# Nine states' products u times B as matmuls with a diagonal, and the low parts of the experts' weights on GpSimd

### What does this kernel compute?

```python
def mamba(x):                                 # x [L, 256], after a layer norm
    xc, z = split(rmsnorm(x) @ in_proj_w.T)
    xc = silu(causal_conv4(xc) + conv_b)
    delta, Bm, Cm = split(xc @ x_proj_w.T)    # ranks 64, 16, 16
    delta = softplus(delta @ dt_proj_w.T + dt_proj_b)
    deltaA = exp(delta[..., None] * -exp(A_log))            # [L, 256, 16 states]
    BX = (delta * xc)[..., None] * Bm[:, None, :]           # u times B, per state
    hs = scan(h_t = deltaA_t * h_(t-1) + BX_t)
    y = einsum('lhn,ln->lh', hs, Cm) + D * xc
    return x + (y * silu(z)) @ out_proj_w.T

def experts(x):                               # top 2 of 8, every expert computed
    h = einsum('td,edf->etf', x, expert_w) + expert_b
    ...
x = x + mamba(ln(x)); x = x + ffn(ln(x)); x = x + ssd(ln(x)); x = x + ffn(ln(x))
```

### Which lines change?

For nine of the 32 steps (8, 10, 12 to 15 of the first block, 3, 5 and 7 of the second) the product u × B no longer comes from VectorE. TensorE turns u and B so that tokens lie on partitions, and ScalarE copies them to SBUF. For each such step ScalarE makes two 128x128 diagonal matrices with B on the diagonal, and four matmuls with the turned u as the stationary operand write u × B into the step's PSUM bank, which takes the place of the broadcast matmul. In the weight split, ScalarE scales the f32 weights in place after it has written the high part, and GpSimd subtracts, in place of a fused multiply and subtract on VectorE. The points in the queues where these pieces stand move: the scale factors one step later, three of four high parts ahead of softplus, the gate into the middle of step 18, the first output projection one step earlier.

```diff
...
     def high(self, act, j):
         act.wait_ge(self.s_step, 4)
-        self.nc.scalar.activation(self.weights.parts[:, j, 0].rearrange("p k n -> p (k n)"),
-                                  self.whole[:, j].rearrange("p k e n -> p (k e n)"), ACT.Copy,
-                                  scale=self.up[:, 0:1]).then_inc(self.s_hi, 1)
-
-    def low(self, dve, j):
-        dve.wait_ge(self.s_hi, j + 1)
-        self.nc.vector.scalar_tensor_tensor(
+        whole = self.whole[:, j].rearrange("p k e n -> p (k e n)")
+        self.nc.scalar.activation(self.weights.parts[:, j, 0].rearrange("p k n -> p (k n)"), whole, ACT.Copy,
+                                  scale=self.up[:, 0:1])
+        self.nc.scalar.activation(whole, whole, ACT.Copy, scale=self.up[:, 0:1]).then_inc(self.s_hi, 1)
+    def low(self, pool, j):
+        pool.wait_ge(self.s_hi, j + 1)
+        self.nc.gpsimd.tensor_tensor(
             self.weights.parts[:, j, 1].rearrange("p k n -> p (k n)"),
-            self.whole[:, j].rearrange("p k e n -> p (k e n)"), self.up[:, 0:1],
-            self.weights.parts[:, j, 0].rearrange("p k n -> p (k n)"), ALU.mult,
-            ALU.subtract).then_inc(self.weights.split, 1)
+            self.whole[:, j].rearrange("p k e n -> p (k e n)"),
+            self.weights.parts[:, j, 0].rearrange("p k n -> p (k n)"), ALU.subtract).then_inc(self.weights.split, 1)
...
-    HT, XC, CV, Z, DBC, DT = range(6)
+    HT, XC, CV, Z, DBC, DT, BT, UT = range(8)
     WARM_UP = 15
+    BY_PE = (8, 10, 12, 13, 14, 15, NS + 3, NS + 5, NS + 7)
...
+        b_turned = sb("b_turned", [P, 2, TB, 2 * NS])
...
+        u_turned = (g[:].rearrange("p k t -> p (k t)"), y2[:].rearrange("p k t -> p (k t)"))
+        b_diag = hT[:].rearrange("p i (k t) -> p i k t", k=TB)
+        def dve_injects(step):
+            return sum(s not in BY_PE for s in range(step + 1))
+        B_TURNED, U_TURNED, DIAGONAL = range(3)
+        operands = [(B_TURNED, 0), (U_TURNED, 0), (DIAGONAL, 8), (DIAGONAL, 10), (DIAGONAL, 12), (DIAGONAL, 13), (B_TURNED, 1),
+                    (DIAGONAL, 14), (DIAGONAL, 15), (U_TURNED, 1)] + [(DIAGONAL, step) for step in BY_PE if step >= NS]
+        def operand(kind, of):
+            return operands.index((kind, of)) + 1
         front_banks = ({HT: front[0][:], XC: front[1][:], CV: front[0][:], Z: spare[:],
-                        DBC: front[0][:], DT: front[1][:]},
+                        DBC: front[0][:], DT: front[1][:], BT: front[0][:], UT: front[0][:]},
                        {HT: Bps[:, 1].rearrange("p i t -> p (i t)"), XC: mix_bank[:],
-                        CV: turn_bank[:], Z: front[1][:], DBC: front[0][:], DT: front[1][:]})
-        order = [(0, HT), (0, XC), (0, CV), (1, HT), (0, DBC), (0, DT), (1, XC), (0, Z), (1, CV), (1, Z), (1, DBC), (1, DT)]
+                        CV: turn_bank[:], Z: front[1][:], DBC: front[0][:], DT: front[1][:],
+                        BT: spare[:], UT: spare[:]})
+        order = [(0, HT), (0, XC), (0, CV), (1, HT), (0, DBC), (0, DT), (1, XC), (0, Z),
+                 (0, BT), (1, CV), (0, UT), (1, Z), (1, DBC), (1, BT), (1, DT), (1, UT)]
...
                 read_out(0, n)
-                if n == 5:
+                if n == 6:
                     split.take_root(pool)
+                if n == 10:
+                    split.low(pool, 0)
+                if n == 14:
+                    split.low(pool, 1)
             for n in range(NS - 1):
                 read_out(1, n)
+                if n == 1:
+                    split.low(pool, 2)
                 if n == 4:
                     ffn.scales(pool, 0)
+                if n == 6:
+                    split.low(pool, 3)
...
+            def turn_b(h):
+                pe.wait_ge(s_dlow, h + 1)
+                if h == 0:
+                    pe.wait_ge(s_bc3, 1)
+                else:
+                    pe.wait_ge(s_sz, 1)
+                for t in range(TB):
+                    mm = nc.tensor.matmul(bank_of(h, BT)[:, 2 * NS * t:2 * NS * (t + 1)], dlow[R:R + 2 * NS, t * P:(t + 1) * P],
+                                          ident[R:R + 2 * NS, R:R + 2 * NS], start=(t == 0), stop=(t == TB - 1),
+                                          skip_group_check=True)
+                mm.then_inc(s_full, 1)
+            def turn_u(h):
+                pe.wait_ge(s_u, h + 1)
+                pe.wait_ge(s_inj, operand(B_TURNED, h))
+                for t in range(TB):
+                    for k in range(KD):
+                        mm = nc.tensor.transpose(bank_of(h, UT)[:, t * D + k * P:t * D + (k + 1) * P],
+                                                 u[:, h, k, t * P:(t + 1) * P], ident[:])
+                mm.then_inc(s_full, 1)
+            def inject(step):
+                h, n = divmod(step, NS)
+                wait_if(pe, s_scan, step - len(bx) + 1)
+                pe.wait_ge(s_inj, operand(DIAGONAL, step))
+                bank = bx[step % len(bx)]
+                for t in range(TB):
+                    for k in range(KD):
+                        mm = nc.tensor.matmul(bank[:, k, t * P:(t + 1) * P], u_turned[h][:, t * D + k * P:t * D + (k + 1) * P],
+                                              b_diag[:, BY_PE.index(step) % 2, t, :], start=(t == 0 and k == 0),
+                                              stop=(t == TB - 1 and k == KD - 1), skip_group_check=True)
+                mm.then_inc(s_B, 1)
...
                 step = NS * h + n
                 if step > 0 and step + 2 < 2 * NS:
-                    broadcast_B(step + 2)
+                    if step + 2 in BY_PE:
+                        inject(step + 2)
+                    else:
+                        broadcast_B(step + 2)
                 if step >= 2:
                     accumulate(step - 2)
...
-                pe.wait_ge(s_bc3, 1)
+                pe.wait_ge(s_inj, operand(U_TURNED, 0))
...
             broadcast_B(2)
+            turn_b(0)
             convs(1, 0, 3)
-            front_pieces = {0: lambda: convs(1, 3, 5), 1: lambda: convs(1, 5, 7), 2: lambda: convs(1, 7, 8),
-                            3: lambda: (in_proj(1, Z, KD, 0), in_proj(1, Z, KD, 1)), 4: lambda: add_up(),
-                            6: lambda: x_proj(1), 8: lambda: dt_proj(1), 10: lambda: accumulate_skip(0)}
+            front_pieces = {0: lambda: convs(1, 3, 5), 1: lambda: convs(1, 5, 7), 2: lambda: (convs(1, 7, 8), turn_u(0)),
+                            3: lambda: (in_proj(1, Z, KD, 0), in_proj(1, Z, KD, 1)), 5: lambda: add_up(),
+                            6: lambda: x_proj(1), 8: lambda: (turn_b(1), dt_proj(1)), 10: lambda: accumulate_skip(0),
+                            15: lambda: turn_u(1)}
...
-            ffn_pieces = {3: lambda: out_proj(0), 5: lambda: accumulate_skip(1), 6: lambda: (pe.wait_ge(split.s_step, 4), turn_pair(0)),
+            ffn_pieces = {2: lambda: out_proj(0), 5: lambda: accumulate_skip(1), 6: lambda: (pe.wait_ge(split.s_step, 4), turn_pair(0)),
...
+            def take_b(h):
+                act.wait_ge(s_full, full(h, BT))
+                nc.scalar.activation(b_turned[:, h], bank_of(h, BT)[:, 0:TB * 2 * NS].rearrange("p (t n) -> p t n", t=TB),
+                                     ACT.Copy).then_inc(s_inj, 1)
+            def take_u(h):
+                act.wait_ge(s_full, full(h, UT))
+                nc.scalar.activation(u_turned[h], bank_of(h, UT), ACT.Copy).then_inc(s_inj, 1)
+            def diagonal(step):
+                h, n = divmod(step, NS)
+                at = BY_PE.index(step)
+                act.wait_ge(s_inj, operand(B_TURNED, h))
+                if at >= 2:
+                    act.wait_ge(s_B, BY_PE[at - 2] + 1)
+                for t in range(TB):
+                    ins = nc.scalar.activation(b_diag[:, at % 2, t, :], ident[:], ACT.Copy, scale=b_turned[:, h, t, n:n + 1])
+                ins.then_inc(s_inj, 1)
...
-            pieces = {0: lambda: split.square(act, 0), 1: lambda: split.square(act, 1), 2: lambda: split.square(act, 2),
-                      3: lambda: split.square(act, 3), 4: lambda: (take_z(0), take_conv(1), take_z(1)), 7: lambda: take_dlow(1),
-                      9: lambda: split.high(act, 0), 10: lambda: split.high(act, 1), 11: lambda: softplus(1)}
+            act.wait_ge(s_a, 2)
+            pieces = {0: lambda: split.square(act, 0), 1: lambda: split.square(act, 1),
+                      2: lambda: split.square(act, 2), 3: lambda: (split.square(act, 3), take_u(0), diagonal(8)),
+                      4: lambda: (take_z(0), take_conv(1), take_z(1)), 6: lambda: diagonal(10), 7: lambda: take_dlow(1),
+                      8: lambda: diagonal(12), 9: lambda: (diagonal(13), take_b(1), split.high(act, 0)),
+                      10: lambda: (diagonal(14), split.high(act, 1)),
+                      11: lambda: (diagonal(15), split.high(act, 2), softplus(1))}
             for n in range(LEAD):
                 decays(0, n)
+            take_b(0)
             for n in range(NS):
```

(32 more changed lines are left out.)

### Where does the old version spend its time?

One profiled execution on the slowest core, in us unless ns is written; L12 is line 12 of the kernel. 1 busy time (PEld: TensorE's weight loads), 2 busy tenths in 40 slices (PEclk: granted clock), 3 DMA queues, 4 the chain that ended last, 5 costly groups with the idle time before them and its releaser, 6 DMA issues. The chain is left out here.

```text
span 231.2 us, 3661 instructions; the slowest of 8 cores (229.0 to 231.2 us)
## 1 busy us (share of the span) xinstructions
PE 194.9 (84%) x1246; PEld 128.8 (56%) x1246; DVE 176.9 (77%) x409; ACT 115.5 (50%) x217; POOL 94.1 (41%) x138
## 2 busy tenths in 40 slices
PE   7798999866567696889898997879897999997981
PEld 7685786322212262534356555755677999964650
DVE  1265999999999979999889775838999757377442
ACT  8134899991688513542133543549851216224240
POOL 6247247665436424645448351302079300002111
PEclk9999999999656679999999999999999999999998
DMA  4999373220302020200000000000012021000000
GB/s 101 257 262 325 125 233 110 91 95 3 91 0 91 0 91 1 91 0 3 0 0 0 0 4 0 1 0 3 0 17 28 10 28 19 3 0 1 3 23 23
DMA packets 18861, 12.32 MB, mean 53 GB/s; under 512 B 11926, under 2 KB 17562, under 8 KB 18842
## 3 DMA queue, kind: packets, MB, share of 16 engines
q1 hardware_dynamic: 18842, 12.08, 19.0%
HBM read 11.25 MB, written 0.29 MB: 50 GB/s over the span
## 5 line engine op out<-in xcount | busy, mean ns | idle before, releaser
L936 POOL TENSOR_TENSOR shared_region<-shared_region,m_c_sb 128x512 f32<-128x512 f32 x31 | 39.3, 1267 | 17.6 <-DVE shared_region L1384 17.4
L1062 PE MATMUL m_yps<-shared_region,ident 128*128 128x512 f32 x64 | 38.8, 694 | 3.9 <-DVE m_g L1394 3.5
L1234 ACT ACTIVATE shared_region<-m_delta,m_a_neg 128x256 f32<-128x256 f32 x64 | 27.5, 496 | 9.4 <-DVE shared_region L1384 6.9
L1062 PEld LDWEIGHTS m_yps<-shared_region,ident 128*128 128x128 f32 x64 | 14.0, 222 | 8.8 <-issue 5.0
L676 DVE SCALAR_TENSOR_TENSOR f_acc<-f_s,f_gate,f_acc 128x256 f32<-128x256 f32 x30 | 15.0, 500 | 2.5 <-ACT f_s L545 1.5
L545 ACT ACTIVATE f_s<-m_front,scale_back 128x512 f32<-128x512 f32 x12 | 8.2, 687 | 17.0 <-PE m_front L496 17.0
L1384 DVE TENSOR_TENSOR_SCAN shared_region<-shared_region,m_carry,m_Bps 128x256 f32<-128x256 f32 x22 | 15.8, 740 | 0.9
L1052 PE MATMUL m_Bps<-m_bc,m_sel 96*128 96x512 bf16 x22 | 9.4, 437 | 7.7 <-DVE shared_region L1384 7.7
L1373 DVE TENSOR_TENSOR m_Bps<-m_u,m_Bps 128x512 f32<-128x512 f32 x22 | 14.9, 676 | 0.0
L1384 DVE TENSOR_TENSOR_SCAN shared_region<-shared_region,m_Bps 128x256 f32<-128x256 f32 x22 | 14.1, 673 | 0.8
L493 PE MATMUL m_front<-f_parts,f_zh 128*128 128x512 f16 x48 | 14.3, 379 | 0.0
(11 more groups left out here) (406 smaller groups left out, 511.1 us busy)
## 6 DMA issues: line engine op xcount, KB each, us to landing
m_c_sb<-m_c_rows SPq DMA_DIRECT2D x8, 512.0 KB, 4.1
split_whole<-in_L_ffn_expert_w SPq DMA_DIRECT2D x8, 256.0 KB, 5.7
s_w_in<-in_L_attn_b_W_in SPq DMA_DIRECT2D x2, 656.0 KB, 8.0
m_w_conv<-in_L_attn_a_conv_w SPq DMA_DIRECT2D x1, 1024.0 KB, 8.6
x_res<-in_L_attn_a_x SPq DMA_DIRECT2D x2, 256.0 KB, 6.5
m_w_in<-in_L_attn_a_in_proj_w SPq DMA_DIRECT2D x2, 256.0 KB, 5.0
s_w_out<-in_L_attn_b_W_out SPq DMA_DIRECT2D x1, 512.0 KB, 8.2
m_w_out<-in_L_attn_a_out_proj_w SPq DMA_DIRECT2D x1, 256.0 KB, 5.7
```

The lines of the kernel that those rows point to most:

```text
L936: nc.gpsimd.tensor_tensor(hc[:, step % NHC], hs[:, step % NHS], bc_mid(c_sb[:, quad % 2, n % NCQ, :], KD), ALU.mult).then_inc(s_hc, 1)
L1062: nc.tensor.matmul(yps[:].rearrange("p k t -> p (k t)"), ident[:], hc[:, step % NHC].rearrange("p k t -> p (k t)"), start=(n == 0), stop=( ...
L1234: ins = nc.scalar.activation(dA[:, step % NDA, m, :], delta[:, h, m, :], ACT.Exp, scale=a_neg[:, m, n:n + 1])
```

### How long did it take before?

| what | value |
|---|---|
| time, median of 3 runs | 232.95 us (232.52 to 233.55) |
| profiled execution, its own time | 232.97 us |
| its span on the slowest core | 231.2 us |
| busy in the whole span | TensorE 194.9, VectorE 176.9, ScalarE 115.5, GpSimd 94.1 us |
| busy from 50 to 110 us of the span | VectorE 56.75, TensorE 45.74, ScalarE 30.69, GpSimd 29.90 us |
| granted TensorE clock, 57.8 to 69.4 us | 0.57 of full speed |
| second block's softplus on ScalarE | 58.34 to 60.91 us (exponential, a table load of 1.28 us, logarithm) |
| VectorE's wait for the first block's output projection | 1.18 us, ending at 84.21 us |

### What was expected?

VectorE was taken to bound the scan steps, with 10.8 us removable at most. The first half's −1.4 us and the second's 4.4 and some 0.5 us won made −6.3 us with what follows shifting along: 226.6 us, range 222.5 to 230.5.

### Faster or slower?

Run time went down by 2.4%.

The kernel after takes 228.05 us in the median (227.04 to 228.42, 4 runs) against 233.25 us (232.52 to 236.28, 4 runs) before: a ratio of 0.976, 95% interval 0.972 to 0.980 (the two medians alone divide to 0.978). The median span of the eight cores of the profiled execution fell from 230.35 to 225.05 us.

The account below looks back on a forecast made before the run.

Parts of the forecast that it names:

- their 10.8 us: VectorE in the scan steps: nine multiplications at 0.67 us and four low parts at 1.2 us, 10.8 us at most.
- What bounds the scans, and what a removed piece is worth: 32 scan steps: VectorE bounds, busy 56.75 of 60 us; a multiplication is worth about 0.67 us, a low part some 1.2.
- ScalarE's queue takes part of it back: Ahead of the second half's softplus: 8.9 us added against 5.48 idle, softplus about 3.4 us later, step_size near 64.4 us.
- the 1.1 assumed: ScalarE ahead of the second half's softplus: copies of about 1.1 us, part of the 8.9 us added to its queue.
- The products of the first block pay little: First half: nothing gained ahead of step_size, 0.5 us lost, then one low part and one multiplication won: −1.4 us.
- TensorE's added matmuls mostly run while VectorE waits: TensorE: the added matmuls mostly run while VectorE waits for softplus; no size given.
- The second block: Second half: three multiplications and two low parts win 4.4 us, plus some 0.5 us of the output projection wait.
- The wait for the output projection: Second half: some 0.5 of VectorE's 1.18 us wait for the output projection is won.
- GpSimd's low parts fit beside the read-outs: GpSimd: low parts of about 2.5 us each fit beside its 1.27 us a step.
- What follows shifts along: Behind the scans: what follows shifts along with the gain, giving −6.3 us in all.
- its 6.0 us: One-for-one rival for u × B back on VectorE: 9 x 0.67 = 6.0 us come back, 234 us; no chance given.
- the idle 5.48 us: ScalarE ahead of the second half's softplus: idle time that stood there to take up the added 8.9 us.

### Why was the prediction nearly right?

The main cause: the kernel is 2.4% faster, 5.2 us in medians, because nine u × B products and four low parts no longer run on VectorE, which bounded the scan steps. Only part of their 10.8 us came through, above all because ScalarE's queue, longer by what it took over, made VectorE wait 3.37 us for the second block's softplus. Taken alone, as spans of cores at full clock against the kernel before, the low parts bring 4.8 us (230.9 to 226.1) and u × B 3.05 (230.9 to 227.85), both together 6.15 (230.9 to 224.75, the last from another set of runs). With only one of the two moved VectorE never waits for softplus; with both it does. With softplus moved ahead of two of the three high parts, VectorE's wait was gone and the step behind it started 2.3 us earlier, counted from the first scan.

- **What bounds the scans, and what a removed piece is worth** (VectorE; 0.67 us a product, 1.2 us a low part): right. Where only the low parts were moved, step 16, the first of the second block, came 2.45 us earlier (39.84 to 37.39 us behind the first scan), which is two low parts. A product takes rather 0.76 us by the distance of starts (71.10 to the scans at 71.86 us in the kernel before).
- **ScalarE's queue takes part of it back**: right in kind, a little large in size. Softplus was put at 61.8 us and started at 60.92; step_size was put at 64.4 and ran at 63.51. Of these 0.9 us, 0.4 are the three copies, which cost about 0.7 us (0.11, 0.48 and 0.11 by the distances of their starts) instead of the 1.1 assumed, and 0.2 a first scan that came earlier on that core. The gain up to step 16 was forecast as 1.4 us and measured as 2.24, from the first scan (39.83 to 37.59).
- **The products of the first block pay little**: this followed from the forecast, in which that block's gain is used up by ScalarE's queue, and was confirmed. With all nine back on VectorE, step 16 started 0.2 us earlier and not later, and the loss was 1.35 us by core spans.
- **TensorE's added matmuls mostly run while VectorE waits**: they cost VectorE nothing there, but ran earlier. Those for the last two steps of the first block were done by 60.2 us, when the wait had just begun.
- **The second block**: forecast 4.9 us, measured 4.30 on the slowest cores (from step 16 to the last read-out 41.11 us before and 36.81 after) and 4.6 in the medians of the eight. The wait for the output projection went in full, 1.18 us instead of the 0.5 forecast, but that move alone brought nothing measurable in the kernel before. Against it stand a new wait of 0.74 us for the gate and 0.69 us on one instruction (1.36 instead of 0.67) held up beside a low part on GpSimd. The wait for the gate stands on two of the eight cores only. There TensorE's clock was 0.57 to 0.59 from 68 to 72 us, against 0.63 to 0.91 on the others; its accumulation ahead of the gate began 42.15 us behind the first scan, against 41.29 on a core without the wait, while GpSimd's read-outs began together (39.39 and 39.40 us).
- **GpSimd's low parts fit beside the read-outs**: right, 2.13 us each against 2.5 forecast. That they hold up VectorE instructions was not in the sum.
- **What follows shifts along**: this is the term that was too large. From the last read-out to the end the slowest core took 121.32 us instead of 120.29 (in the medians of the eight 120.9 instead of 120.3). On that core TensorE was granted 0.57 of its clock from 88 to 92 us, and the last gate waited 0.89 us for it instead of 0.43; the rest, about 0.6 us, came later, and a lower clock in the third layer, told below, fits it.

In the span of the slowest core 5.7 us came through (231.2 to 225.5), where 6.3 were forecast: 0.8 more than forecast up to step 16, 0.6 less in the second block, 1.0 less behind the scans, and 0.2 from a first scan that came earlier. That the total came so close is partly luck, as the first of these covers about half of the next two. Predicted were 226.6 us, measured 228.05.

The last 1 us of loss was read from traces and not isolated by a run. The size that u × B has alone also rests on a kernel whose low parts on VectorE were held up beside GpSimd by 2.4 us, so it differs from its 6.0 us for two reasons that were not parted further. And both kernels with one part alone keep the other moves in the queues, among them the earlier projection, whose wait can go only once.

### What carries over to other kernels?

When work moves off the busiest engine, follow the queue that takes it over to the next hand-back: here everything placed ahead of softplus cost its full length as soon as the idle 5.48 us there were used up. Two offloads that lean on the same queue need not add up (4.8 and 3.05 gave 6.15 us), so put what the next stage waits for ahead of what is merely due later. And look what a longer GpSimd instruction overlaps: it can hold the very engine it relieves. When rows of two cores or two executions are compared, count them from a common event: here the first scan alone lay 1.31 us apart, more than half of the 2.29 us that were to be read.

### What did the runs show of the hardware?

A VectorE instruction with two SBUF inputs, started within a GpSimd instruction, ended about as late as if it had begun when GpSimd's ended: a low part at 58.23 us took 2.05 us beside a read-out from 57.94 to 59.21, and 1.26 us at 70.78, when the read-out was over. An f32 minimum from SBUF to SBUF likewise took 1.11 us (56.13) beside a low part that ended at 56.95, and 0.43 us before. The scans, which read one operand from PSUM, kept their 0.65 to 0.75 us beside the same read-outs. The Trainium skill, SBUF — State Buffer, section Who interferes with whom, calls this an exclusive lock on a shared port pair, held for a whole instruction: a VectorE instruction with two SBUF inputs contends with a GpSimd instruction that reads SBUF, and one in a 2-port mode contends with GpSimd. The trace agrees where GpSimd came first, with 0.8 us lost in each of the three cases with the low parts on VectorE, and 0.7 to 1.1 us on four further instructions.

TensorE's granted clock also fell where the kernel before had kept it. From 160 to 168 us it was 0.79 on six cores of the kernel after, 0.58 on one and 1.00 on one; before, all eight had 1.00 from 160 to 176 us. Why is open. Windows of the kernel after in the third layer, the slowest core and then another (stretch, length, then busy us and count for TensorE, weight loads, VectorE, ScalarE and GpSimd, then clock, DMA share, GB/s):

```profile
160.00:168.00 8.00, 7.08 (x95) 5.98 (x95) 7.70 (x17) 4.28 (x12) 5.54 (x4) 0.79 0.15 16
```

```profile
160.00:168.00 8.00, 7.05 (x107) 6.01 (x107) 7.70 (x16) 4.28 (x12) 5.78 (x4) 1.00 0.15 16
```

With the same program and nearly the same busy time, one core was granted 0.79 and got 95 matmuls done, the other 1.00 and 107. Behind that the first core's state update stood 0.60 us for TensorE, and the other's did not:

```profile
170.52 1.62 DVE L2582 SCALAR_TENSOR_TENSOR s_st<-s_st,s_ecs,s_sps 128x64 f32<-128x64 f32 x8 [0.60 <-PE s_sps L2135]
```

```profile
169.41 1.62 DVE L2582 SCALAR_TENSOR_TENSOR s_st<-s_st,s_ecs,s_sps 128x64 f32<-128x64 f32 x8
```
